# A one-core vision tower whose token-wise work goes from 22 tiles of 108 tokens to 18 tiles of 128, with attention kept in groups of three images

## The chip, the core and the metric

The kernel runs on one core of a Trainium2 chip. The metric is the device time of one execution in microseconds (us), as the median of several runs. The core has a matrix engine (TensorE; PE in the profile, its weight loads PEld), a vector engine (DVE), a scalar engine (ACT), a general engine (GpSimd; POOL) and a queue that only issues transfers (SyncE; SP). Every engine takes its instructions strictly in the order in which the program gives them, and waits at semaphores for the others.

## The reference, cut to what matters

There are 64 images of 96x96 pixels. Each becomes 36 tokens of width D = 192, so there are 2304 tokens. All data are float32.

```python
h = tokens(x) @ W.T + b                                # 64 x 36 x 192, 768 inputs a token
# first block, on n = layernorm(h): 12 heads of 16
q, k = rope(rmsnorm(n @ Wq.T + bq, g)), rope(rmsnorm(n @ Wk.T + bk, g))
v = n @ Wv.T + bv
h = h + (square(q k^T / 16) * causal) v @ Wo.T         # within each image of 36 tokens
# second block, on n = layernorm(h): router over 8 experts, top 2
combine = top2(softmax(n @ Wg.T + bg))
delta = ((n A^T + ba) * combine) Bm^T + combine @ bb   # rank 16 per expert
qkv = n @ Wqkv.T + bqkv + 2 * delta
h = h + softmax(q k^T / 4) v @ Wproj.T + bproj         # within each image
```

Only attention mixes tokens, and only within an image of 36 tokens. Everything else is done token by token.

## The kernel before

**Tiling.** A tile is three images, T = 108 tokens, and the 64 images make TILES = 22 tiles (the last overlaps its neighbour by two images). One tile goes through the whole network: `tokens`, `turn_xn`, `project_qk1`, `project_v1`, `turn_qk1`, `scores1`, `values1`, `output1`, then `turn_x2`, `gate`, `turn_cat`, `project_qk2`, `project_v2`, `scores2`, `turn_s2`, `turn_nm`, `shift`, `values2`, `output2`. The tiles are pipelined: step n of an engine's list does `tokens` for tile n, `values1` for tile n-3, `values2` for tile n-6, and so on, in an order written out by hand in each engine's `step(n)`. One step of PE is the work of one whole tile.

**Attention.** Three heads share a weight load. `split_k1` and `split_k2` on DVE (through `split_heads`, L747) spread the keys of three heads into block form with `hmask`, and ACT copies the queries into `q1` and `q2`. `values1` (L382) and `values2` (L535) need the values of three heads as a block diagonal: head h of image i in partitions h*36 to h*36+35 of `v1x` or `v2x`, at its own column block, and zeros elsewhere. [...] There are three images and three heads, so nine transfers of 36 rows x 64 floats for each.

**Weights.** The weights of q2 and k2 have each group of 48 channels padded to 64, and `project_qk2` (L451 to L453) computes q2 and k2 already transposed: for each of four 128-channel pieces it loads three weight sets of 128 columns and runs 108 tokens against each. `values1` and `values2` load 64 columns a matmul, of which 48 are used.

**SP's list.** In each step SP issues one `load`, then `spread2`, `spread1` and one `store`:

```python
            def step(n):
                if NB <= n < TILES: load(n)
                if runs(n - 8): spread2(n - 8)
                if runs(n - 5): spread1(n - 5)
                if runs(n - 10): store(n - 10)
```

`spread1` of a tile waits for ACT's copy of v1, and `values1` of the same tile waits until the nine transfers have landed. On POOL, `v1x` and `v2x` are zeroed (L950, L951) before the small product `rope` (L953), which waits for a load.

Of the kernel before, what the change touches and what calls it, by code (L numbers as in the profile page):

```python
# [5 lines left out]
def vit_tower(nc, x_tiles, w_tok, b_tok, w_qkv1, w_o1, g_rows, rope_rows, causal_keep, head_rows,  # L6
# [3 lines left out]

    fp32 = mybir.dt.float32
# [5 lines left out]
    TILES, P, CK, T = x_tiles.shape  # L17
    D = w_tok.shape[2]
    DH = 16
# [4 lines left out]
    IMG = T // S  # L24
    CH = 2
    HH = H // (2 * CH)
    PB = P // 2
    CP = 2 * CH
    BLK = HH + 1
    E = 8  # L30
    R = w_lora.shape[0]
    RANK = R // E
    QK = 2 * CH * P
# [5 lines left out]
    NH = 4  # L39

    with ExitStack() as ctx:
# [10 lines left out]
        tok_b = sb("tok_b", [T, D])  # L52
# [5 lines left out]
        qkv2_w0 = sb("qkv2_w0", [P, QK + D])  # L58
        qkv2_w1 = sb("qkv2_w1", [D2 + 1 + E, QK + D])
        lora_sb = sb("lora_sb", [R, QK + D])  # L60
        o2_w = sb("o2_w", [P, CH, D])
        proj_b = sb("proj_b", [T, D])
        ident = sb("ident", [P, P])
        keep = sb("keep", [T, S])
        hmask = sb("hmask", [P, HH])
        shift_in = sb("shift_in", [P, CP, T])
        shift_w = sb("shift_w", [P, CP, T], fp32r)
        sum_w = sb("sum_w", [T, PB])
        g_sb = sb("g_sb", [T, 2 * DH])
        rope_sb = sb("rope_sb", [T, 2 * DH])  # L70
        rope = sb("rope", [T, 2 * DH])
        warm = sb("warm", [T, 1])
        minus_half = sb("minus_half", [T, 2 * H])

        x_sb = sbs("x_sb", [P, CK, T])
        h0 = sbs("h0", [T, D], n=NH)
        stat0 = sbs("stat0", [T, 6])
        mv0 = sbs("mv0", [T, 2])
        var0 = sbs("var0", [T, 1])
        rstd0 = sbs("rstd0", [T, 1])  # L80
        xn = sbs("xn", [T, 2 * P])
        xnT = sbs("xnT", [P, 2, T])
        sq = sbs("sq", [T, 2 * H, DH + 1])
        ms = sbs("ms", [T, 2 * H])
        rms = sbs("rms", [T, 2 * H])
        own = sbs("own", [T, 2 * H, DH])
        other = sbs("other", [T, 2 * H, DH])
        rot = sbs("rot", [T, 2 * H, DH])
        qkr = sbs("qkr", [T, 2 * CP, PB])
        v1 = sbs("v1", [T, HH, PB])  # L90
        v1x = sbs("v1x", [T, IMG, BLK * PB])
        k1 = sbs("k1", [P, CH * IMG, HH, S])
        q1 = sbs("q1", [P, CH, 2, T])
        pat = sbs("pat", [T, CP * IMG, S])
        z1T = sbs("z1T", [P, CH, T])
        h1 = sbs("h1", [T, D])
        h1b = sbs("h1b", [T, D])
        stat1 = sbs("stat1", [T, 6])
        mv1 = sbs("mv1", [T, 2])
        var1 = sbs("var1", [T, 1])  # L100
        rstd1 = sbs("rstd1", [T, 1])
        xc = sbs("xc", [T, 2 * P])
        x2T = sbs("x2T", [P, 2, T])
        nmax = sbs("nmax", [T, 1])
        ex = sbs("ex", [T, 2 * E])
        exsum = sbs("exsum", [T, 1])
        rsum = sbs("rsum", [T, 1])
        top = sbs("top", [T, E])
        top2 = sbs("top2", [T, E])
        rest = sbs("rest", [T, 2 * E])  # L110
        picked = sbs("picked", [T, E])
        hw = sbs("hw", [T, E, RANK])
        catT = sbs("catT", [P, 2, T])
        v2 = sbs("v2", [T, HH, PB])
        v2x = sbs("v2x", [T, IMG, BLK * PB])
        k2 = sbs("k2", [P, CH * IMG, HH, S])
        q2 = sbs("q2", [P, CH, 2, T])
        s2 = sbs("s2", [T, CP, T])
        nm = sbs("nm", [T, H])
        nm2 = sbs("nm2", [T, 2, H], fp32r)  # L120
        nmT = sbs("nmT", [P, T], fp32r)
        prob = sbs("prob", [T, CP, IMG, S])
        rden = sbs("rden", [P, CH, T])
        z2T = sbs("z2T", [P, CH, T])
        out_sb = sbs("out_sb", [T, D])

        banks = [ctx.enter_context(nc.psum_tensor(f"bank{i}", [P, 512], fp32)) for i in range(8)]
        ps_tok = banks[4][0:T, 0:D]
        ps_xnT = banks[3][:, 0:2 * T]
        ps_qk1 = banks[1][0:T, 0:2 * D]  # L130
        ps_v1 = banks[5][0:T, 0:D]
        ps_t1 = banks[5][:, 0:4 * T]
        ps_s1 = banks[5][0:T, 0:4 * T]
        ps_z1 = banks[7][:, 0:CH * T]
        ps_y1 = banks[0][0:T, 0:D]
        ps_x2T = banks[2][:, 0:2 * T]
        ps_gate = banks[2][0:T, 0:R + E]
        ps_cat = banks[1][:, 0:2 * T]
        ps_t2 = banks[0][:, 0:4 * T]
        ps_v2 = banks[3][0:T, 0:D]  # L140
        ps_s2 = banks[6][0:T, 0:4 * T]
        ps_sa = banks[2][0:T, 0:4 * T]
        ps_nmT = banks[3][0:2 * H, 0:T]
        ps_z2 = banks[7][:, 0:CH * T]
        ps_den = banks[7][:, CH * T:2 * CH * T]
        ps_y2 = banks[5][0:T, 0:D]
# [23 lines left out]
        v1_spread = [sem(f"v1_spread{i}") for i in range(NB)]  # L170
        sq_set, ms_set, rms_set = sem("sq_set"), sem("ms_set"), sem("rms_set")
        own_set, other_set, rot_set, qkr_set = sem("own_set"), sem("other_set"), sem("rot_set"), sem("qkr_set")
        t1_done, k1_set, q1_set = sem("t1_done"), sem("k1_set"), sem("q1_set")
# [10 lines left out]
        v2_spread = [sem(f"v2_spread{i}") for i in range(NB)]  # L184
# [7 lines left out]
        ZEROS = 2 * NB + 1  # L192
        PADS = 5 * NB

        def runs(t):
            return 0 <= t < TILES

        def upto(t):

            return min(t + 1, TILES)  # L200
# [5 lines left out]
        def pairs(ap):  # L206
            return ap.rearrange("p (c t) -> p c t", c=CH)

# [3 lines left out]
        def _(sp):  # L212
# [4 lines left out]

            def spread1(t):
                if t == 0:
                    sp.wait_ge(zeros_set, ZEROS)  # L220
                sp.wait_ge(v1_copied, t + 1)
                for i in range(IMG):
                    for h in range(HH):
                        sp.dma_start(v1x[t % NB][h * S:(h + 1) * S, i, h * PB:(h + 1) * PB],
                                     v1[t % NB][i * S:(i + 1) * S, h, :]).then_inc(v1_spread[t % NB], 16)

            def spread2(t):
                if t == 0:
                    sp.wait_ge(zeros_set, ZEROS)
                sp.wait_ge(v2_copied, t + 1)  # L230
                for i in range(IMG):
                    for h in range(HH):
                        sp.dma_start(v2x[t % NB][h * S:(h + 1) * S, i, h * PB:(h + 1) * PB],
                                     v2[t % NB][i * S:(i + 1) * S, h, :]).then_inc(v2_spread[t % NB], 16)
# [22 lines left out]
            sp.dma_start(proj_b[:, :], b_proj.broadcast_to([T, D])).then_inc(last_in, 16)  # L257
# [7 lines left out]
            for n in range(TILES + 10):  # L265
                step(n)
# [4 lines left out]
        def _(pe):  # L271
# [3 lines left out]

            def tokens(t):
                if t >= 1:
                    pe.wait_ge(h0_set, t)
# [8 lines left out]
            def turn_xn(t):  # L287
                if t >= 4:
                    pe.wait_ge(v2_copied, t - 3)
                if not runs(t - 4):  # L290
                    if t >= 5:
                        pe.wait_ge(nmT_copied, t - 4)
                    if t >= 1:
                        pe.wait_ge(xnT_copied, t)
                if t == 0:
                    pe.wait_ge(ident_in, 16)
                pe.wait_ge(xn_set, t + 1)
                for c in range(2):
                    mm = transpose(ps_xnT[:, c * T:(c + 1) * T], xn[t % NB][:, c * P:(c + 1) * P])
                mm.then_inc(xnT_done, 1)  # L300

            def project_qk1(t):
                if t >= 3:
                    pe.wait_ge(cat_copied, t - 2)
                if not runs(t - 3):
                    if t >= 1:
                        pe.wait_ge(sq_set, t)
                    if t >= 1:
                        pe.wait_ge(own_set, t)
                    if t >= 1:  # L310
                        pe.wait_ge(other_set, t)
# [8 lines left out]
            def project_v1(t):  # L320
                if t >= 1:
                    pe.wait_ge(square_set, t)
                if not runs(t - 1):
                    if t >= 1:
                        pe.wait_ge(k1_set, t)
                    if t >= 1:
                        pe.wait_ge(q1_set, t)
                    if t >= 6:
                        pe.wait_ge(out_set, t - 5)
                    if t >= 1:  # L330
                        pe.wait_ge(v1_copied, t)
# [8 lines left out]
            def turn_qk1(t):  # L340
                if t >= 5:
                    pe.wait_ge(out_set, t - 4)
                if not runs(t - 5):
                    pe.wait_ge(v1_copied, t + 1)
                    if t >= 1:
                        pe.wait_ge(square_set, t)
                    if t >= 1:
                        pe.wait_ge(k1_set, t)
                    if t >= 1:
                        pe.wait_ge(q1_set, t)  # L350
# [697 lines left out]
```

## Time and profile before

| | us |
|---|---|
| median of 3 runs | 422.98 (421.96 to 423.62) |
| the profiled execution | 423.61 |
| its span from first to last instruction | 421.8 |
| PE busy | 395.4 (94%) |
| DVE, POOL, ACT busy | 238.3, 157.4, 124.0 |
| mean granted clock of TensorE | 0.953 |

The profile is of one execution. About 1.8 us of its time lie outside the span that the trace covers. A TensorE record is one pass of a matmul: a float32 matmul makes two records, a transpose one. SP's transfers are not in the busy row; the trace shows when SP issues each (a duration on SPq is the time for which SP is occupied by issuing, not the time for which data move).

### The profile page before, as it was taken

The numbers are of one execution on the slowest core, as the hardware profiler recorded it, in microseconds if no ns is written. First come the engines' busy times: TensorE is split into PE (matmuls) and PEld (weight loads), VectorE is DVE, ScalarE is ACT, GpSimd is POOL, SyncE is SP. The second block draws the span as 40 slices with busy tenths as digits, with TensorE's granted clock in tenths as the row PEclk, the third lists the DMA queues.
The fourth block names the chain that finished last, engine by engine and source line by source line (L and its number), as shares of the span: only waits on it lengthen the run. The fifth ranks groups of instructions, "written<-read, shape, count | busy, mean of one in ns | idle before, by whom it ended". The sixth has DMA issues, their size and how long they took to land.

```text
span 421.8 us, 9242 instructions
## 1 busy us (share of the span) xinstructions
PE 395.4 (94%) x3454; PEld 359.2 (85%) x3454; DVE 238.3 (57%) x766; ACT 124.0 (29%) x376; POOL 157.4 (37%) x122
## 2 busy tenths in 40 slices
PE   3869899899999999999999999999999999997983
PEld 2657699798998989989999899898998998997962
DVE  5242666564576555655656457665565576573542
ACT  1011333232422424314133242241431432431220
POOL 4135543433614425245243361442515524620200
PEclk9595999899999999999999999999999999998995
DMA  7621110110101102011011010110000000001000
GB/s 213 216 57 36 36 37 13 46 40 12 49 14 49 49 13 50 20 42 50 15 49 41 22 48 14 50 49 14 17 14 19 18 13 20 18 13 29 5 18 25
DMA packets 27824, 16.35 MB, mean 39 GB/s; under 512 B 20507, under 2 KB 24572, under 8 KB 27782
## 3 DMA queue, kind: packets, MB, share of 16 engines
q1 hardware_dynamic: 26726, 15.26, 14.1%
q10 hardware_dynamic: 1056, 0.52, 0.5%
q8 instruction: 28, 0.46, 0.5%
q14 instruction: 14, 0.11, 0.1%
HBM read 10.28 MB, written 1.82 MB: 29 GB/s over the span
## 4 chain that ended last, share of the span: by engine, by line
PE 86%; DMA 5%; issue 4%; SPq 2%; DVE 1%; ACT 1%; POOL 1%; DVEq 0%; POOLq 0%
PE bank L283 10%; PE bank L382 8%; PE bank L274 7%; PE bank L535 6%; PE bank L366 6%; PE bank L483 6%; PE bank L452 4%; PE bank L453 4%; PE bank L451 4%; DMA x_sb<-in_x_tiles 4%; PE bank L316 4%; PE bank L551 4%; PE bank L400 4%; PE bank L317 3%; PE bank L528 3%
## 5 line engine op out<-in xcount | busy, mean ns | idle before, releaser
L921 POOL TENSOR_TENSOR rms<-ms,minus_half 108x24 f32<-108x24 f32 x22 | 91.9, 4178 | 3.2 <-DVE ms L709 3.2
L747 DVE TENSOR_TENSOR k<-bank,hmask 128x648 f32<-128x648 f32 x44 | 36.6, 833 | 44.1 <-PE bank L274 40.9
L283 PEld LDWEIGHTS bank<-tok_w,x_sb 128*108 128x108 f32 x264 | 47.0, 187 | 16.7 <-issue 9.2
L283 PE MATMUL bank<-tok_w,x_sb 128*108 128x192 f32 x264 | 51.4, 348 | 8.5 <-DMA x_sb<-in_x_tiles 4.5
L830 DVE TENSOR_REDUCE nm<-bank 108x12 f32<-108x432 f32 x22 | 13.4, 608 | 73.1 <-PE bank L274 73.1
L916 POOL TENSOR_TENSOR rstd<-var,minus_half 108x1 f32<-108x1 f32 x22 | 11.9, 541 | 107.8 <-DVE var L775 107.8
L928 POOL TENSOR_TENSOR pat<-pat,keep 108x432 f32<-108x432 f32 x22 | 24.3, 1103 | 63.0 <-ACT pat L606 63.0
L382 PEld LDWEIGHTS bank<-pat,v1x 108*64 108x64 f32 x528 | 33.6, 215 | 9.6 <-issue 9.6
L382 PE MATMUL bank<-pat,v1x 108*64 108x36 f32 x528 | 36.0, 291 | 4.0 <-issue 3.7
L644 ACT CAST nmT<-bank 24x108 fp32r<-24x108 f32 x22 | 5.2, 238 | 113.6 <-PE bank L274 113.6
L844 DVE RECIPROCAL rden<-bank 128x216 f32<-128x216 f32 x22 | 32.7, 1485 | 6.3 <-PE bank L535 6.0
L535 PEld LDWEIGHTS bank<-prob,v2x 108*64 108x64 f32 x528 | 35.0, 213 | 1.0
L453 PE MATMUL bank<-catT,lora_sb 128*128 128x108 f32 x176 | 34.0, 275 | 0.0
L451 PE MATMUL bank<-x2T,qkv_w 128*128 128x108 f32 x176 | 34.0, 275 | 0.0
L452 PE MATMUL bank<-catT,qkv_w 73*128 73x108 f32 x176 | 34.0, 275 | 0.0
L535 PE MATMUL bank<-prob,v2x 108*64 108x36 f32 x528 | 33.5, 280 | 0.0
L911 POOL TENSOR_TENSOR rstd<-var,minus_half 108x1 f32<-108x1 f32 x22 | 13.3, 603 | 53.3 <-DVE var L699 53.3
L366 PE MATMUL bank<-q,k 128*108 128x72 f32 x264 | 29.4, 261 | 1.8 <-ACT q L601 1.8
L366 PEld LDWEIGHTS bank<-q,k 128*108 128x108 f32 x264 | 27.2, 177 | 2.2 <-DVE k L747 2.0
L483 PEld LDWEIGHTS bank<-q,k 128*108 128x108 f32 x264 | 28.2, 174 | 0.6 <-issue 0.6
L483 PE MATMUL bank<-q,k 128*108 128x72 f32 x264 | 28.0, 255 | 0.4 <-ACT q L635 0.4
L451 PEld LDWEIGHTS bank<-x2T,qkv_w 128*128 128x128 f32 x176 | 26.7, 192 | 0.0
(105 smaller groups left out, 777.6 us busy)
## 6 DMA issues: line engine op xcount, KB each, us to landing
x_sb<-in_x_tiles SPq DMA_DIRECT2D x21, 324.0 KB, 3.1
v1x<-v SPq DMA_DIRECT2D x198, 9.0 KB
v2x<-v SPq DMA_DIRECT2D x198, 9.0 KB
out_h<-out_sb SPq DMA_DIRECT2D x22, 81.0 KB
tok_w<-in_w_tok SPq DMA_DIRECT2D x3, 192.0 KB, 3.4
o_w<-in_w_o SPq DMA_DIRECT2D x2, 192.0 KB, 8.2
qkv_w<-in_w_qkv SPq DMA_DIRECT2D x1, 352.0 KB
lora_sb<-in_w_lora SPq DMA_DIRECT2D x1, 352.0 KB
```

Of the source, the lines that this page charges most:

```text
L274: return nc.tensor.transpose(dst, src, ident[0:n, 0:n])
L283: mm = nc.tensor.matmul(ps_tok, x_sb[t % NB][:, c, :], tok_w[:, c, :], start=(c == 0), stop=(c == CK - 1))
L366: mm = nc.tensor.matmul(dst[:, c, :, at], keys[:, c * IMG + i, :], q1[t % NB][:, c, :, at], start=True, stop=True)
L382: mm = nc.tensor.matmul(ps_z1[half * PB:(half + 1) * PB, c * T + i * S:c * T + (i + 1) * S], v1x[t % NB][:, i, cp::CP], pat[t % NB][:, cp ...
L451: nc.tensor.matmul(dst, qkv2_w0[:, c], x2T[t % NB][:, 0, :], start=True, stop=False)
L452: nc.tensor.matmul(dst, qkv2_w1[:, c], catT[t % NB][0:D2 + 1 + E, 0, :], start=False, stop=False)
L453: mm = nc.tensor.matmul(dst, lora_sb[:, c], catT[t % NB][:, 1, :], start=False, stop=True)
L483: mm = nc.tensor.matmul(dst[:, c, :, at], keys[:, c * IMG + i, :], q2[t % NB][:, c, :, at], start=(c == 0 and i == 0), stop=False, skip_gr ...
L535: mm = nc.tensor.matmul(ps_z2[half * PB:(half + 1) * PB, c * T + i * S:c * T + (i + 1) * S], v2x[t % NB][:, i, cp::CP], prob[t % NB][:, cp ...
L747: return nc.vector.tensor_tensor(dst, src.rearrange("p (b j) -> p b j", j=S).unsqueeze(2).broadcast_to([P, CH * IMG, HH, S]), hmask[:, :]. ...
L844: nc.vector.reciprocal(rden[t % NB][:, :, :], pairs(ps_den)).then_inc(rden_set, 1)
L921: nc.gpsimd.tensor_tensor(rms[t % NB][:, :], ms[t % NB][:, :], minus_half[:, :], ALU.pow)\
```

## The change

- **Token-wise work** is cut in TILES = 18 tiles of 128 tokens, whatever images these belong to. 64 x 36 is 18 x 128, so nothing is computed twice.
- **Attention** runs over NG = 22 groups: 20 of three images and 2 of two images. `q1`, `k1T`, `q2`, `k2T`, `z1T` and `z2T` become rings over tokens, from which a group takes its images and in which a tile takes its 128 tokens; writes that cross a ring's end are cut in two.
- Work follows three calls: `front(n, op)` runs a tile's op at step FRONT_STEP, `back(n, op)` at BACK_STEP, `group(n, op)` runs a group's. Tile work is thus in 18 of 22 steps. PE's pipeline gets deeper: `values2` and `output2` come 9 steps after `tokens` (6 and 7 before).
- **Spreading.** A 128-token tile holds whole images and pieces of images. `spread1` and `spread2` issue three transfers (one a head) for each image or piece. An image cut by a tile's end is moved in two pieces. The tiles have 4 or 5 images or pieces, 80 in all, so 12 or 15 transfers a tile and 240 for each of v1 and v2; of these 144 move 36 rows and 96 move 4 to 32 rows. There were 198 of 36 rows.
- **Values** load 48 weight columns a matmul instead of 64.
- **q2 and k2** are projected token-major in three matmuls of 384 columns (`project_qk2`), copied to `qk2` by ACT, and transposed by four transposes (`turn_qk2`); ACT then fills `q2` and `k2T`. `split_k2` and `split_k1` read the rings in SBUF in two instructions instead of one.
- On POOL, `rope` comes before the zeroing (eight buffers of 576 columns; before, six of 768).

The diff, cut to its core:

```diff
+    GROUPS = [(3 * i, 3) for i in range(IMAGES // 3 - 1)] + [(IMAGES - 4, 2), (IMAGES - 2, 2)]
+    FRONT_STEP = [min(g for g in range(NG) if span(g)[0] + span(g)[1] > P * t) for t in range(TILES)]
+    BACK_STEP = [group_of(P * t + P - 1) for t in range(TILES)]
+    def images_of(t):
+        found = []
+        for m in range(P * t // S, (P * t + P - 1) // S + 1):
+            first, last = max(m * S, P * t), min((m + 1) * S, P * t + P)
+            found.append((m, first - m * S, first - P * t, last - first))
+        return found
...
             def spread1(t):
                 sp.wait_ge(v1_copied, t + 1)
-                for i in range(IMG):
+                for m, j, row, count in images_of(t):
+                    g = group_of(m * S)
+                    if g >= NV:
+                        sp.wait_ge(z1_done, g - NV + 1)
                     for h in range(HH):
-                        sp.dma_start(v1x[t % NB][h * S:(h + 1) * S, i, h * PB:(h + 1) * PB],
-                                     v1[t % NB][i * S:(i + 1) * S, h, :]).then_inc(v1_spread[t % NB], 16)
+                        sp.dma_start(v1x[g % NV][h * S + j:h * S + j + count, m - GROUPS[g][0], h * PB:(h + 1) * PB],
+                                     v1[t % NW][row:row + count, h, :]).then_inc(v1_spread[g % NV], 16)
...
             def step(n):
-                if NB <= n < TILES: load(n)
-                if runs(n - 8): spread2(n - 8)
-                if runs(n - 5): spread1(n - 5)
-                if runs(n - 10): store(n - 10)
+                front(n, load_next)
+                front(n - 2, spread1)
+                back(n - 9, store)
+                back(n - 5, spread2)
...
             def project_qk2(t):
-                for m in range(2 * CH):
-                    dst, c = ps_t2[:, m * T:(m + 1) * T], slice(m * P, (m + 1) * P)
-                    nc.tensor.matmul(dst, qkv2_w0[:, c], x2T[t % NB][:, 0, :], start=True, stop=False)
-                    nc.tensor.matmul(dst, qkv2_w1[:, c], catT[t % NB][0:D2 + 1 + E, 0, :], start=False, stop=False)
-                    mm = nc.tensor.matmul(dst, lora_sb[:, c], catT[t % NB][:, 1, :], start=False, stop=True)
+                c = slice(0, 2 * D)
+                nc.tensor.matmul(ps_qk2, x2T[t % NB][:, 0, :], qkv2_w0[:, c], start=True, stop=False)
+                nc.tensor.matmul(ps_qk2, catT[t % NB][0:D2 + 1 + E, 0, :], qkv2_w1[:, c],
+                                 start=False, stop=False)
+                nc.tensor.matmul(ps_qk2, catT[t % NB][:, 1, :], lora_sb[:, c],
+                                 start=False, stop=True).then_inc(qk2_done, 1)
+            def turn_qk2(t):
+                for m in range(2 * CH):
+                    mm = transpose(ps_t2[:, m * P:(m + 1) * P], qk2[t % NB][:, m * C:(m + 1) * C])
...
+            def step(n):
+                back(n - 27, project_qk2)
+                group(n - 31, values2)
+                front(n - 22, tokens)
+                group(n - 30, turn_nm)
+                back(n - 26, turn_x2)
+                back(n - 27, turn_qk2)
+                group(n - 25, scores1)
+                group(n - 30, shift)
+                back(n - 26, gate)
+                front(n - 23, turn_xn)
+                front(n - 24, project_v1)
+                back(n - 27, project_v2)
+                back(n - 31, output2)
+                front(n - 23, project_qk1)
+                group(n - 25, values1)
+                group(n - 29, scores2)
+                back(n - 26, turn_cat)
+                back(n - 25, output1)
+                front(n - 24, turn_qk1)
+                group(n - 29, turn_s2)
```

How SP's list looks in the middle of the program. Before, one step of SP and the start of the next (the shape is rows x floats, the number behind a name is the buffer):

```order
L233 DMA v2x<-v_0 36x64 x9
L224 DMA v1x<-v_0 36x64 x9
L238 DMA out_h<-out_sb 108x192
L216 DMA x_sb<-in_x_tiles 128x648
L233 DMA v2x<-v_1 36x64 x9
```

After, one step of SP:

```order
L286 DMA x_sb<-in_x_tiles 128x768
L302 DMA v1x<-v_2 16x64 x3
L302 DMA v1x<-v_2 36x64 x9
L302 DMA v1x<-v_2 4x64 x3
L319 DMA out_h<-out_sb 128x192
L314 DMA v2x<-v_2 24x64 x3
L314 DMA v2x<-v_2 36x64 x6
L314 DMA v2x<-v_2 32x64 x3
```

The step now has 27 spreading transfers where each had 18, and v1's stand ahead of v2's.

PE's list from the transposes of `turn_s2` to the first scores, before (twelve matmuls of `project_qk2`, four sets of the three shown, stand between the tokens and the next transposes; one set is printed here):

```order
L528 MATMUL bank<-prob,sum_w 64x216 x2
L535 MATMUL bank<-prob,v2x 64x36 x12
L316 MATMUL bank<-qkv_w,xnT 108x384
L317 MATMUL bank<-qkv_w,xnT 108x384
L283 MATMUL bank<-tok_w,x_sb 108x192 x6
L274 MATMUL bank<-ident,nm_0 24x108
L274 MATMUL bank<-ident,qkr 128x108 x4
L451 MATMUL bank<-x2T,qkv_w 128x108
L452 MATMUL bank<-catT,qkv_w 128x108
L453 MATMUL bank<-catT,lora_sb 128x108
```

After, the same place:

```order
L510 MATMUL bank<-qkv_w,x2T 128x384
L511 MATMUL bank<-qkv_w,catT 128x384
L513 MATMUL bank<-lora_sb,catT 128x384
L596 MATMUL bank<-prob,sum_w 64x216 x2
L602 MATMUL bank<-prob,v2x 48x36 x12
L369 MATMUL bank<-tok_w,x_sb 128x192 x6
L355 MATMUL bank<-ident,nm_1 24x108
L355 MATMUL bank<-ident,xc 128x128 x2
L355 MATMUL bank<-ident,qk_2 96x128 x4
L432 MATMUL bank<-q,k_0 108x2x36 x6
```

The twelve matmuls of 108 columns have become three of 384, with four transposes behind the tokens; the values' matmuls write 48 rows instead of 64.

## Rows read from the trace of the kernel before

**Rows 1.** The page's head and part 1: busy us, share, records.
```profile
span 421.8 us, 9242 instructions
PE 395.4 (94%) x3454; PEld 359.2 (85%) x3454; DVE 238.3 (57%) x766; ACT 124.0 (29%) x376; POOL 157.4 (37%) x122
```

**Rows 2.** Windows: stretch, its length, busy of each engine, clock, DMA share, GB/s.
```profile
180.00:220.00 40.00, 40.00 (x375) 36.81 (x375) 23.11 (x76) 12.96 (x40) 17.78 (x11) 1.00 0.16 40
```

**Rows 3.** Chain that ended last, one step: start, us, work.
```profile
200.00 0.83 PE bank L551 x4
200.83 0.74 PE bank L274 x8
...
202.23 0.52 PE bank L528 x4
202.74 1.35 PE bank L535 x24
...
204.91 0.65 PE bank L317 x2
...
207.98 0.22 PE bank L451 x2
...
210.84 0.34 PE bank L514 x4
211.18 1.15 PE bank L366 x12
...
215.60 1.56 PE bank L382 x24
217.17 0.83 PE bank L551 x4
```

**Rows 4.** Timeline of SP's queue: start, us, line, transfers.
```profile
215.72 6.80 SPq L233 DMA_DIRECT2D v2x<-v  x9
222.57 6.77 SPq L224 DMA_DIRECT2D v1x<-v  x9
229.38 0.54 SPq L238 DMA_DIRECT2D out_h<-out_sb  x1
229.97 0.36 SPq L216 DMA_DIRECT2D x_sb<-in_x_tiles  x1
232.89 2.27 SPq L233 DMA_DIRECT2D v2x<-v  x3
```

**Rows 5.** Instructions by tile or line: ns of one (min/median/max), first and last start.
```profile
L224 SPq DMA_DIRECT2D v1x<-v x198: 713/714/1432, 23.0 to 379.8; - x198
L950 POOL MEMSET v1x<- x3: 738/739/739, 0.8 to 3.5; 108x768 f32 x3
...
L238 SPq DMA_DIRECT2D out_h<-out_sb x22: 303/537/547, 109.2 to 419.8; - x22
...
L252 SPq DMA_DIRECT2D qkv_w<-in_w_qkv x1: 305/305/305, 8.3 to 8.3; - x1
```

**Rows 6.** SP's timeline in the fill.
```profile
23.02 6.89 SPq L224 DMA_DIRECT2D v1x<-v  x9
...
62.10 7.37 SPq L233 DMA_DIRECT2D v2x<-v  x9
```

**Rows 7.** POOL's timeline at the start, with the idle time before.
```profile
12.07 0.25 POOL L953 TENSOR_TENSOR rope<-rope_sb,g_sb 108x32 f32<-108x32 f32 x1 [7.17 <-DMA rope_sb<-in_rope_rows]
```

**Rows 8.** PE's timeline in the drain.
```profile
396.88 1.51 PE L535 MATMUL bank<-prob,v2x 108*64 108x36 f32 x24
...
405.92 1.52 PE L535 MATMUL bank<-prob,v2x 108*64 108x36 f32 x24
...
414.07 1.60 PE L535 MATMUL bank<-prob,v2x 108*64 108x36 f32 x24
```

**Rows 9.** Windows around a short idle of PE, columns as in rows 2.
```profile
379.70:382.40 2.70, 0.49 (x9) 0.52 (x10) 0.44 (x2) 0.74 (x2) 0.00 (x0) 1.00 0.16 43
382.40:385.80 3.40, 3.40 (x29) 3.18 (x28) 0.00 (x0) 0.63 (x2) 0.00 (x0) 0.50 0.10 18
```

More of the change, by code:

```diff
@@ L38, in vit_tower, with span, group_of, fronts @@
     NB = 3
-    NH = 4
+    NH = 6
+    NV = 4
+    NW = 4
+    QRING = 16 * S
+    ZRING = 6 * P
+    GROUPS = [(3 * i, 3) for i in range(IMAGES // 3 - 1)] + [(IMAGES - 4, 2), (IMAGES - 2, 2)]
+    NG = len(GROUPS)
+    def span(g):
+        return GROUPS[g][0] * S, GROUPS[g][1] * S
+    def group_of(token):
+        return sum(1 for first, _ in GROUPS if first * S <= token) - 1
+    FRONT_STEP = [min(g for g in range(NG) if span(g)[0] + span(g)[1] > P * t) for t in range(TILES)]
+    BACK_STEP = [group_of(P * t + P - 1) for t in range(TILES)]
+    def fronts(n):
+        return sum(1 for m in FRONT_STEP if m <= n)
+    def backs(n):
+        return sum(1 for m in BACK_STEP if m <= n)
+    def groups(n):
+        return min(max(n + 1, 0), NG)
+    def front(n, op):
+        if n in FRONT_STEP:
+            op(FRONT_STEP.index(n))
+    def back(n, op):
+        if n in BACK_STEP:
+            op(BACK_STEP.index(n))
+    def group(n, op):
+        if 0 <= n < NG:
+            op(n)
+    def pieces(first, count, ring):
+        at = first % ring
+        head = min(count, ring - at)
+        return [(at, 0, head)] + ([(0, head, count - head)] if head < count else [])
+    def images_of(t):
[4 more added lines that the diff above has]
+        return found
+    SPREAD = []
+    for g in range(NG):
+        parts = sum(1 for t in range(TILES) for m, _, _, _ in images_of(t) if group_of(m * S) == g)
+        SPREAD.append(16 * HH * parts + (SPREAD[g - NV] if g >= NV else 0))
     with ExitStack() as ctx:
@@ L287, in turn_xn @@
             def turn_xn(t):
[L288 to L294, printed above, removed]
+                n = FRONT_STEP[t]
+                after(other_set, fronts(n - 1))
+                after(xnT_copied, fronts(n - 1))
                 if t == 0:
@@ L340, in turn_qk1 @@
             def turn_qk1(t):
[L341 to L350, printed above, removed]
+                n = FRONT_STEP[t]
+                after(q2_set, backs(n - 3))
@@ L531, in values2 @@
-                for i in range(IMG):
+                    nc.tensor.matmul(ps_z2[half * PB:(half + 1) * PB, CH * n * S:2 * CH * n * S], sum_w[:, :],
+                                     rows[:, :, half, :], start=True, stop=True)
+                for i in range(n):
                     for c in range(CH):
@@ L613, in copy_x2T, with copy_z1 @@
+            def copy_z1(g):
+                act.wait_ge(z1_done, g + 1)
+                first, n = span(g)
+                old = (first + n - 1 - ZRING) // P
+                if old >= 0:
+                    act.wait_ge(y1_done, old + 1)
+                z = pairs(ps_z1[:, 0:CH * n])
+                for at, off, count in pieces(first, n, ZRING):
+                    op = copy(z1T[:, :, at:at + count], z[:, :, off:off + count])
+                op.then_inc(z1_copied, 1)
             def copy_x2T(t):
@@ L677, in _ @@
             act.wait_ge(pads_set, PADS)
-            for n in range(TILES + 5):
+            for n in range(NG + 17):
                 step(n)
@@ new lines, in divide @@
+            def divide(g):
+                dve.wait_ge(rden_set, g + 1)
+                first, n = span(g)
+                old = (first + n - 1 - ZRING) // P
+                if old >= 0:
+                    dve.wait_ge(y2_done, old + 1)
+                z = pairs(ps_z2[:, 0:CH * n])
+                for at, off, count in pieces(first, n, ZRING):
+                    op = nc.vector.tensor_tensor(z2T[:, :, at:at + count], z[:, :, off:off + count],
+                                                 rden[g % NB][:, :, off:off + count], ALU.mult)
+                op.then_inc(z2_set, 1)
```

856 lines of the change are left out of this document (439 added, 417 removed).

## The prediction, on record before the changed kernel was run

> **What bounds the kernel now.** I read four views, in this order. The busy row puts PE first, busy in 94% of the span, with DVE at 57%, POOL at 37% and ACT at 29% [rows 1]. The windows show how this looks in the middle: PE is busy for 40 of 40 us at full clock [rows 2]. The chain that ended last then gives the price of a step: `output2` (L551) starts at 200.00 and again at 217.17, with nothing but PE between, so one step of one 108-token tile is 17.17 us [rows 3]. 22 steps are 378 us of a span of 421.8; the other 44 us are the fill and the drain of the pipeline. The last view is the one that matters for this change: the timeline of SP's queue. In the same step SP issues nine transfers for v2 from 215.72 to 222.52, nine for v1 from 222.57 to 229.34, a store and a load, and is done at 230.33; it starts again at 232.89 [rows 4]. So SP, which is in no busy row, works 14.6 us of each 17.17. Its rate is 6.81 us (222.57 to 229.38) for nine, 0.757 us from one transfer's start to the next. PE is the bound, but SP is only 2.6 us behind it.
>
> **What PE saves.** I split the 17.17 us. A group's part is both scores (1.15 each), both values (1.56 and 1.35), the sums (0.52), `shift` (0.34), and five transposes at 0.74 / 8 = 0.0925 (0.46): 6.5 us. The tile's part is the remaining 10.6 [rows 3].
> - `project_qk2` was twelve matmuls of 0.22, 2.67 us. It becomes three of 384 columns, of which L317 shows one at 0.65, plus four transposes of some 0.1: 2.35, so 0.3 less [rows 3].
> - The transposes move 128 columns instead of 108; at most 10 x 0.0925 x 20/108 = 0.17 more [rows 3]. In the matmuls of 192 and 384 columns the tokens are the side that is loaded, and 20 more columns of load lie under the matmul of the one before; I take that as free. A tile: 10.5.
> - 48 instead of 64 weight columns in the values: between nothing and a quarter of 2.91, 0.73. I take the quarter, as a weight load is what these short matmuls have most of. A group of three: 5.8; of two: 3.9.
>
> PE after: 18 x 10.5 + 20 x 5.8 + 2 x 3.9 = 313 us, against 378. By PE alone this is 65 us less, 14.2 a step. DVE (10.8 us a step now) and POOL (7.2) get 18 instead of 22 tile parts; ACT (5.6) gains some 2 us a tile for three copies. None comes near 14.2 [rows 1].
>
> **What SP gains.** 480 spreading transfers instead of 396. The price of a transfer of 36 rows is known: its 198 issues have minimum 713 and median 714 ns [rows 5], 0.757 with the gap. The price of a cut one, 4 to 32 rows, no row shows; 192 of the 480 are cut. Upper bound: the same 0.757. Lower bound: the cheapest issues of the queue, 0.303 to 0.305, with the gap 0.35 [rows 5]. Which end? The cheap ones move more rows (a store of 108 rows, a load of 73) than the dear one (36), so rows do not set the price; what sets the dear one apart is that both of its sides are in SBUF, and a cut one is of that kind. I take 0.757. Then SP has 480 x 0.757 = 363 us of spreading against PE's 313, and SP becomes the bound.
>
> At this place a rule of the Trainium skill speaks the other way. The transfer engines are used for a share of 0.16 only [rows 2]. By the Trainium skill, Perfetto Trace Analysis, DMA Optimizations, cutting transfers may help when the DMA engines are mostly idle; then SP's additions would be free and the sum PE's, the first rival below. The same page (What "DMA-bound" means) names the other case, an issuing sequencer whose track is solid with transfers; here that track is 85% full, and which case it is depends on the price above.
>
> **The sum.**
> - Start: 26. The first spread starts at 23.0 now [rows 6]. POOL does `rope` first, which waits until 12.07 for its load [rows 7], and only then zeroes eight buffers of 576 columns, 0.74 x 576 / 768 = 0.55 each [rows 5], 4.4 us. The first `power0`, `turn_xn` and all behind move. Between 0 and 5 us; I take 3.
> - Steps 2 to 5: 46. Spread2 starts now three steps behind the first spread1, 39.1 us later [rows 6], 13 us a step. It now comes four steps behind. Bounds: 54 transfers at 0.757, 41 us, and 4 x 13, 52. SP reaches step 6 at 72.
> - SP steps 6 to 23: 399 transfers x 0.757 = 302; 12 stores at 0.58; 9 loads at 0.40; some 120 waits more at 0.03 (6.80 with a wait, 6.77 without [rows 4]): 316 us, 17.6 a step, to 388. Does SP run through? PE asks in step s+1 at `values1` for what spread1 issued in step s. Ahead of that place in the order stand `project_v1`, `project_v2` and `output2` of step s+1, so all that SP waits for in its next round is done by then: PE waits, SP does not.
> - The end: 46. Spread1 of step 22 is done 21 us before 388, at 367. That lets PE into the rest of step 23 (7) and steps 24 to 30. Steps of the drain take 9.0 and 8.2 us now, and from the last `values2` to the end 7.7 [rows 8]. Three steps with tile work (10, 11, 11), three almost without (7, 7, 6), and the last (8): 67, to 434.
>
> The span is 434 to 435 against 421.8. The profiled execution lasts 423.6, 1.8 more than its span, and lies 0.6 above the median of 422.98. **Predicted: 436 us**, 3% slower. The range of this case alone is 424 to 450, from the bounds of start (5), steps 2 to 5 (11) and the drain (some 8).
>
> What is hidden: PE's 65 us, behind SP. The cover in a step with 27 to 30 transfers is 21 to 23 us of SP over 16.3 of PE. In the light steps, with 12 transfers (SP steps 8, 11, 17), SP catches up what it is behind.
>
> **The rivals.**
> 1. *Cut transfers are cheap, and PE stays the bound* (the other side). 40% of the 453 transfers up to step 23 are cut, 181. Each 0.1 us off their price is 18 us. At 0.68 the kernels are equal; that is the point where it decides. At 0.5 SP needs 270 us for steps 6 to 23, 15 a step, and PE's own 14.4 plus small waits between its stages take over: 67 + 18 x 14.4 + 60 for the seven last steps + 10 for such waits, about 393. For it: a piece has half the rows on average. Against: 73 and 108 rows issue faster than 36 [rows 5]. 0.25 for all below 0.67, half of it near 393.
> 2. *Equal.* A price of 0.67 to 0.70, or start and drain on the short side: 421 to 425. 0.07.
> 3. *The clock makes PE worse than SP.* After an idle of about 2.2 us the granted clock was 0.50 for 3.4 us, which costs 1.7 [rows 9]. In SP-bound steps PE idles 5 us, and one such dip is inside these 5. If the clock were at half for half of each step, PE would need 16.3 + 8 = 24 us in the eleven full steps against SP's 21.3: 30 us more, 466. It limits itself, since a slower PE idles less. 0.05.
> 4. My forecast, SP as the bound with cut transfers at 0.70 to 0.76: 0.63.
>
> **How the numbers follow.** About 0.5% (2 us) is what a measurement of this kernel can tell from no change. Faster: 0.25. Same: 0.07. Slower: 0.63 + 0.05 = 0.68. The range 400 to 450 leaves out the PE-bound half of rival 1 (0.12) and the clock case with the far ends (0.07).
>
> **What would show it.** If right: SP's timeline without a gap from about 70 to 390 us, a cut transfer's issue at about 714 ns, PE idle before `values1` by a transfer `v1x<-v` in most steps, PE busy about 315 to 340 us, and granted clock dips behind these waits. Wrong if issues of 4 to 32 rows last clearly under 0.6 us, or if SP waits for ACT's copies in the middle (then PE bounds), or if `values2` waits for `v2x` in the drain (then the end is later than 434).

## The result, and the profile after

| | before | after |
|---|---|---|
| median of the timed runs, same chip | 423.3 us (4 runs) | 429.3 us (4 runs) |
| profiled execution, its span | 423.6, 421.8 | 429.2, 427.4 |
| PE busy, records | 395.4, 3454 | 358.8, 2866 |

The changed kernel is slower: ratio 1.012, 95% interval 1.008 to 1.016. Forecast were 436 us, that is 3%. The time lies in the range; the mechanism is the one forecast, its size is about twice too large. PE lost 37 us of busy time and 588 TensorE records, and nothing of it reached the end. Ratios go by the faster executions of each kernel: of the four of experiment 8 one took 541.8 us, where the others took 377, at a mean granted clock of 0.55, and it is the one that was profiled, so no view of that kernel is shown. First the page after: head, busy row and the chain that ended last, by engine.

```profile
span 427.4 us, 8442 instructions
PE 358.8 (84%) x2866; PEld 305.8 (72%) x2866; DVE 221.8 (52%) x702; ACT 137.1 (32%) x396; POOL 136.3 (32%) x108
...
PE 41%; SPq 40%; POOL 4%; issue 4%; DMA 4%; DVE 2%; ACT 1%; ACTq 0%
```

Beside [rows 1], PE falls from 94% to 84% of the span. The busy row still has PE on top. The chain shows more: SP's queue, which has no row among the busy engines, now carries 40% of it. In the kernel before it carried 2%:

```profile
PE 86%; DMA 5%; issue 4%; SPq 2%; DVE 1%; ACT 1%; POOL 1%; DVEq 0%; POOLq 0%
```

The costliest waits of PE and its weight loads, with total, times and longest, show where PE stands still:

```profile
PEld bank L448 <- issue: 55.7, 22, 10.4
...
PE bank L448 <- DMA v1x<-v: 43.0, 10, 10.1
```

L448 is `values1`: PE waits there 43 us in ten waits for a spreading transfer. SP's timeline (start, us, line, transfers) is where [rows 4, 6] go on:

```profile
26.32 9.17 SPq L302 DMA_DIRECT2D v1x<-v  x12
...
58.16 20.98 SPq L302 DMA_DIRECT2D v1x<-v  x27
79.24 9.52 SPq L314 DMA_DIRECT2D v2x<-v  x12
...
186.04 11.16 SPq L314 DMA_DIRECT2D v2x<-v  x15
197.25 0.52 SPq L286 DMA_DIRECT2D x_sb<-in_x_tiles  x1
197.88 11.79 SPq L302 DMA_DIRECT2D v1x<-v  x15
209.71 0.44 SPq L319 DMA_DIRECT2D out_h<-out_sb  x1
...
357.39 9.04 SPq L302 DMA_DIRECT2D v1x<-v  x12
366.47 0.52 SPq L319 DMA_DIRECT2D out_h<-out_sb  x1
...
378.91 9.50 SPq L314 DMA_DIRECT2D v2x<-v  x12
...
401.36 9.14 SPq L314 DMA_DIRECT2D v2x<-v  x12
410.55 15.09 SPq L319 DMA_DIRECT2D out_h<-out_sb  x3
```

Where no row is left out, each begins within 0.15 us of the end of the one before. Where a step took SP 17.17 us with 2.6 us of rest in it [rows 4], there is next to no rest left from 58 to 410: the waits that the profile lists for SP in this stretch add up to 3.6 us. The drain on PE (start, us, line, matmuls, and in brackets the idle time before):

```profile
363.25 0.94 PE L448 MATMUL bank<-pat,v1x 108*48 108x36 f32 x16 [10.09 <-DMA v1x<-v]
364.12 2.44 PE L551 MATMUL bank<-q,k 96*108 96x72 f32 x12
...
408.65 1.24 PE L602 MATMUL bank<-prob,v2x 108*48 108x36 f32 x24
...
416.24 0.88 PE L602 MATMUL bank<-prob,v2x 108*48 108x36 f32 x16
...
420.79 0.88 PE L602 MATMUL bank<-prob,v2x 108*48 108x36 f32 x16
```

PE's last wait for a transfer ends at 363.25. From there it needs 64.2 us to the end. What the waits do to the clock stands in the windows (length, busy of PE, PEld, DVE, ACT, POOL, granted clock, DMA share, GB/s): 1.00 in a stretch without a wait, about half in one around and behind a wait of 5.8 us (its PE line stands first).

```profile
130.37 1.31 PE L448 MATMUL bank<-pat,v1x 108*48 108x36 f32 x24 [5.81 <-DMA v1x<-v]
...
182.32:197.17 14.85, 14.85 (x139) 13.31 (x137) 8.97 (x32) 6.11 (x19) 4.22 (x5) 1.00 0.08 17
129.20:136.00 6.80, 5.63 (x44) 5.44 (x45) 0.55 (x2) 0.92 (x3) 0.00 (x0) 0.51 0.06 12
...
357.90:381.80 23.90, 18.54 (x126) 16.83 (x127) 8.44 (x27) 3.78 (x11) 2.08 (x3) 0.50 0.08 18
```

### The profile page after: what moved, and what is told of

Its sections match the earlier page's. It is cut to its first block, busy times and chain, and to the rows that moved or that the text cites. A ratio compares the mean times of both kernels' runs of the same rounds, so it can differ in the third digit from the quotient of the medians.

```text
span 427.4 us, 8442 instructions
## 1 busy us (share of the span) xinstructions
PE 358.8 (84%) x2866; PEld 305.8 (72%) x2866; DVE 221.8 (52%) x702; ACT 137.1 (32%) x396; POOL 136.3 (32%) x108
## 2 busy tenths in 40 slices
DMA packets 27742, 15.93 MB, mean 37 GB/s; under 512 B 20843, under 2 KB 25004, under 8 KB 27702
## 4 chain that ended last, share of the span: by engine, by line
PE 41%; SPq 40%; POOL 4%; issue 4%; DMA 4%; DVE 2%; ACT 1%; ACTq 0%
SPq L302 21%; SPq L314 18%; PE bank L551 6%; PE bank L355 6%; PE bank L448 5%; DMA v1x<-v 4%; PE bank L369 4%; PE bank L602 3%; PE bank L463 3%; POOL rms L1054 2%; PE bank L596 2%; PE bank L615 2%; PE bank L510 2%; PE bank L511 2%; PE bank L513 2%
## 5 line engine op out<-in xcount | busy, mean ns | idle before, releaser
L1054 POOL TENSOR_TENSOR rms<-ms,minus_half 128x24 f32<-128x24 f32 x18 | 76.6, 4258 | 3.8 <-DVE ms L828 3.8
L448 PE MATMUL bank<-pat,v1x 108*48 108x36 f32 x512 | 27.6, 266 | 44.9 <-DMA v1x<-v 43.0
L448 PEld LDWEIGHTS bank<-pat,v1x 108*48 108x48 f32 x512 | 25.3, 185 | 55.7 <-issue 55.7
L369 PE MATMUL bank<-tok_w,x_sb 128*128 128x192 f32 x216 | 45.0, 363 | 7.1 <-DMA tok_w<-in_w_tok 5.9
L369 PEld LDWEIGHTS bank<-tok_w,x_sb 128*128 128x128 f32 x216 | 39.7, 212 | 9.9 <-DMA x_sb<-in_x_tiles 4.1
L972 DVE RECIPROCAL rden<-bank 128x216 f32<-128x216 f32 (+1 forms) x22 | 32.2, 1464 | 17.2 <-PE bank L602 17.2
L551 PE MATMUL bank<-q,k 96*108 96x72 f32 x256 | 37.6, 311 | 2.0 <-DVE k L868 1.2
L551 PEld LDWEIGHTS bank<-q,k 96*108 96x108 f32 x256 | 34.1, 220 | 3.5 <-ACT prob L764 1.4
L432 PE MATMUL bank<-q,k 96*108 96x72 f32 x256 | 28.1, 260 | 0.2 <-DVE k L868 0.2
L602 PEld LDWEIGHTS bank<-prob,v2x 108*48 108x48 f32 x512 | 26.8, 184 | 1.5
L432 PEld LDWEIGHTS bank<-q,k 96*108 96x108 f32 x256 | 27.0, 178 | 0.9 <-issue 0.8
L602 PE MATMUL bank<-prob,v2x 108*48 108x36 f32 x512 | 25.6, 256 | 0.0
```

The lines of the kernel that those rows point to most:

```text
L369: mm = nc.tensor.matmul(ps_tok, x_sb[t % NB][:, c, :], tok_w[:, c, :], start=(c == 0), stop=(c == CK - 1))
L432: mm = nc.tensor.matmul(dst[:, c, :, i * S:(i + 1) * S], k1[g % NB][:, c, i, :], q1[:, c, :, at:at + S], start=True, stop=True)
L448: mm = nc.tensor.matmul(ps_z1[half * PB:half * PB + HH * DH, (c * n + i) * S:(c * n + i + 1) * S], v1x[g % NV][:, i, cp::CP], pat[g % NB][ ...
L551: mm = nc.tensor.matmul(dst[:, c, :, i * S:(i + 1) * S], k2[g % NB][:, c, i, :], q2[:, c, :, at:at + S], start=(c == 0 and i == 0), stop=F ...
L602: mm = nc.tensor.matmul(ps_z2[half * PB:half * PB + HH * DH, (c * n + i) * S:(c * n + i + 1) * S], v2x[g % NV][:, i, cp::CP], prob[g % NB] ...
L972: nc.vector.reciprocal(rden[g % NB][:, :, 0:n], pairs(ps_z2[:, CH * n:2 * CH * n])).then_inc(rden_set, 1)
```

## The experiments

Every ratio is to the kernel before on the same chip (424.3 to 424.6 us in all of them).

**1. A third of the transfers left out.** In the changed kernel the transfers of the third head are not issued for either value, so the attention output is incomplete.

```
-                    for h in range(HH):
+                    for h in range(2):
                         sp.dma_start(v1x[...], v1[...])   # and v2x
```

> The changed kernel, in which the spreading of the third head's values is left out (so that head's values are missing from the output): 320 transfers instead of 480, all else the same. If SP's issuing sets the pace (theory 1): SP falls to 320 x 0.735 = 235 us of spreading, below PE's 313, PE becomes the bound, and the time is 390 to 402 us; the waits of PE at values1 for v1x are gone. If PE's own new order and its deeper pipeline hold it, and SP's list is full only because it follows (theory 2): 420 to 429 us, PE's idle time elsewhere.

Measured: 369.4 us, ratio 0.872 (0.867 to 0.877). That is 60 us below the changed kernel, with the same PE program, and all of PE's waits for `v1x` are gone; now SP waits for ScalarE's copies (total, times, longest):

```profile
SPq L302 <- ACT v L663: 37.7, 12, 7.6
```

So the 160 transfers held the kernel up, by their issuing or by their landing; experiment 2 tells which. The time is 21 us below even the lower end that I gave for a PE-bound kernel. Where my 393 went wrong is worked out in the next section.

**2. The third head of v2 issued by ScalarE.** All work is done; one transfer stands behind each of five operations of ScalarE in a step.

```
 spread2:           -for h in range(HH):   +for h in range(HH - 1):
+                        act.dma_start(v2x[g % NV][h * S + j:h * S + j + count, ...], v2[...])   # h = HH - 1
```

> The changed kernel with all of its work; the 80 transfers of v2's third head are issued from ACT's queue, one behind each of five ACT operations a step, instead of from SP's. Theory 1: SP has 400 transfers, 14.5 us a step where PE needs 14.4, so the two are level: 398 to 410 us, a part of it lost because an issue of 0.6 to 0.75 us stands ahead of ACT's copies. Theory 2: no faster than 425 us, as nothing of PE's is taken away and ACT gets 57 us more.

Measured: 385.6 us, ratio 0.910 (0.903 to 0.916), 12 us below the range I gave, which was built on the same step of PE as my 393. It is faster than either kernel, with the same transfers, the same bytes and the same PE program as the changed one. What was short was the issuing of SP, neither the transfer engines nor the landing. Waits for `v1x` fall from 43.0 us to

```profile
PE bank L448 <- DMA v1x<-v: 8.5, 6, 3.1
```

**3. The kernel before with the cut alone.** The middle image of each tile is moved as 20 and 16 rows, 24 transfers a step instead of 18; nothing else changes.

```
-                for i in range(IMG):
+                for i, j, count in [(0, 0, S), (1, 0, 20), (1, 20, 16), (2, 0, S)]:
```

> The kernel before, in which only the middle image of each tile is moved in two pieces of 20 and 16 rows: 24 spreading transfers a step instead of 18, the same bytes, no other change. Theory 1 with the prices of the changed kernel's trace (0.707 us for 20 rows, 0.588 for 16, 0.714 for 36, each with 0.042 of gap): SP needs 12 x 0.757 + 6 x 0.75 + 6 x 0.63 + 1.0 = 18.4 us a step against PE's 17.17, so 20 to 28 us more: 443 to 451 us. If SP's issuing were hidden whatever its length (theory 2): 423 us.

Measured: 469.7 us, ratio 1.106 (1.097 to 1.114): 45 us for the same bytes in more pieces, the sign and cause of the first theory, and 19 us more than the upper end I gave. One step of SP (columns as before):

```profile
216.07 8.88 SPq L233 DMA_DIRECT2D v2x<-v  x12
224.99 8.71 SPq L224 DMA_DIRECT2D v1x<-v  x12
233.75 0.54 SPq L238 DMA_DIRECT2D out_h<-out_sb  x1
234.33 0.36 SPq L216 DMA_DIRECT2D x_sb<-in_x_tiles  x1
234.74 8.74 SPq L233 DMA_DIRECT2D v2x<-v  x12
```

That step is 18.7 us, without a rest, where the kernel before had 2.6 us of rest [rows 4]. From the first v2 spread at 61.87 to the 20th at 424.34 the 19 steps are 19.08 on average, 362.5 us; thirteen issues of 1 to 1.7 us in the whole run make 0.4 of that. In the kernel before the same stretch takes 319.1 us (62.10 to 381.17), 16.79 a step, as its last steps are shorter than 17.17. So 43 of the 46 us of span lie there and 3 in the rest of the drain. My range missed both ends of this difference: 18.4 for 19.08 (13 us), and 17.17 for 16.79 (7 us).

**4. The kernel before with 48 weight columns alone.**

```
-    BLK = HH + 1
+    BLK = HH          # and the z destinations are 48 rows, with the bank zeroed once
```

> The kernel before with one part of the change alone: the values' matmuls load 48 weight columns instead of 64. In the changed kernel 24 such matmul records take 1.25 us (values1) and 1.10 (values2) at full clock, where the kernel before has 1.56 and 1.35: 0.56 us less a step. PE is the bound there and SP has 2.6 us of slack a step, so all of it should show: 22 x 0.56 = 12 us, 411 us. If the shorter rows come from the new order around them and not from the 48 columns: 421 to 424.

Measured: 414.5 us, ratio 0.980 (0.972 to 0.988), span 410.0. In a kernel that PE bounds, this part of the change is worth 9.8 us by the medians and 11.8 by the spans (I had expected 12). A full step takes 16.49 us where it took 17.17 [rows 3] (`output2` in the chain: start, us):

```profile
212.13 0.83 PE bank L551 x4
...
228.62 0.83 PE bank L551 x4
```

That is 0.68 a step; I had taken 0.73. Part of 22 x 0.68 = 15 is lost at the start, as the first v2 spread begins at 64.6 instead of 62.1.

**5. The changed kernel with 64 weight columns.** The mirror image: the same part taken out of the kernel that SP bounds.

```
-        v1x = sbs("v1x", [KEYS, 3, HH * PB], n=NV)
+        v1x = sbs("v1x", [KEYS, 3, CP * PB], n=NV)     # and v2x; 64 destination rows
```

> The changed kernel with the 64 weight columns of the kernel before in both values (buffers of 768 columns again). It costs PE 20 x 0.5 = 10 to 12 us in all (the same edit the other way was worth 11.8 us in the kernel before). Theory (SP's queue sets the pace, PE's savings are hidden): only what lies in the start (1.5 us more zeroing) and in the seven last steps (7 x 0.5) is seen, 430 to 435. Rival (PE is partly the bound): 438 to 442.

Measured: 431.9 us, ratio 1.018 (1.014 to 1.023), and the profiled span is the same 427.5. The busy row:

```profile
PE 377.4 (88%) x2866; PEld 323.7 (76%) x2866; DVE 220.3 (52%) x702; ACT 137.3 (32%) x396; POOL 137.0 (32%) x108
```

PE works 18.6 us more than in the changed kernel, and the time moves by 2.6 at most. So 48 columns are worth 10 to 12 us in one kernel and next to nothing in the other.

**6. Zeroing first.** GpSimd zeroes the value buffers before `rope`.

```
+            for i in range(NV):
+                nc.gpsimd.memset(v1x[i][:, :, :], 0.0)...      # and v2x
             pool.wait_ge(consts_in, 16 * 2)
             nc.gpsimd.tensor_tensor(rope[...], ...)
```

> The changed kernel with one edit: GpSimd zeroes the eight value buffers before it computes the rope table, not after. Theory: the first spread (26.3 us in the changed kernel, 23.0 in the one before) is late because the zeroing, and with it the normalisation behind it, waits for the rope rows; since SP's queue then runs without a gap to the end, all of the gain stays: first spread at about 23.3, time about 426. Rival: the first spread is set by the loads and the first values projection; first spread stays at 26, time 429.

Measured: ratio 0.987 (0.980 to 0.993), which rests on the three lowest of ten runs (416.8, 418.0 and 422.9 us); all ten lie between 416.8 and 428.3 with a median of 423.8, and the profiled span is 421.8 (427.4 in the changed kernel). The gain is 5.5 us by the medians of all runs and by the profile, and about 11 by the ratios; its size is known no better. In the profile the first spread starts 4.8 us earlier (at 21.5, where I had expected 23.3), and the last v2 spread 8.3 us:

```profile
21.53 9.16 SPq L302 DMA_DIRECT2D v1x<-v  x12
...
393.04 9.14 SPq L314 DMA_DIRECT2D v2x<-v  x12
```

The order on GpSimd costs nearly the upper bound of 5 that I had, not 3, and the gain is not lost on the way: PE's last wait for a transfer ends 8.0 us earlier (355.30). It had grown, as slow single issues took 3 us less here than in the changed kernel; the rest to the end then took 66.5 us instead of 64.2, at a granted clock of 0.65 instead of 0.69.

**7. The last tile's images in the opposite order.** Only the first spread of tile 17 changes: the pieces of group 20 come last of its 12 transfers, not first.

```
-                for m, j, row, count in images_of(t):
+                for m, j, row, count in images_of(t)[::-1 if t == TILES - 1 else 1]:
```

> The changed kernel with one edit: the four images of the last tile are issued in the opposite order by the first spread, so that those of group 20 come last of the 12 transfers instead of first. In the changed kernel the values of group 20 start at 363.3, 3.1 us before the tile's last transfer (SP's issues run to 366.4). Theory (the drain begins when the group's own pieces have landed, not when the tile's last transfer has): values1 of group 20 starts about 4 us later, at 367 to 368, and the end moves by the same, 431 to 434. Rival (the drain is set by something else, such as SP's second spreads, which run to 410): start later, end unchanged, 429.

Measured: 435.6 us, ratio 1.026 (1.020 to 1.031), span 431.8 (+4.4). PE at the same place:

```profile
366.42 0.94 PE L448 MATMUL bank<-pat,v1x 108*48 108x36 f32 x16 [13.62 <-DMA v1x<-v]
```

The spread starts at 356.06 here and at 357.39 in the changed kernel. From its start to `values1` it is 10.4 us instead of 5.9, 4.5 more: the drain begins when the group's own pieces have landed. That the end moves by just as much (4.4) is chance: `values1` starts 3.2 us later than in the changed kernel, and from there to the end it is 65.4 us instead of 64.2. By the medians the kernel is 6.3 us slower, and its time lies just above the 431 to 434 that I gave.

**8. Both third heads issued by ScalarE**, with v1's behind five more of its operations, and **9.** the same with the zeroing first.

```
+                front(n - 12, third1(i))      # v1, besides  back(n - 15, third(i))  for v2
```

> The changed kernel, all its work done, with the third head's transfers of both values issued from ScalarE's queue, one behind each of ScalarE's other operations: 160 issues of some 0.7 us (112 us) on an engine that is busy for 137, and SP is left with 320. Theory (issue on one queue was the bound, PE is the next): SP needs about 14 us a step less a third, PE-bound, 368 to 378. Rival (ScalarE is late with its copies once it issues up to ten transfers a step): 386 or more, with PE waiting for ACT.

> The kernel in which ScalarE's queue takes the third head of both spreads (377.4 us), with the value buffers zeroed first. In the changed kernel the zeroing first brought the first spread from 26.3 to 21.5 and the span down by 5.6. Theory (the start is a term of its own, before any bound): 371 to 374. Rival (PE sets the pace now and the early start runs into PE's own fill): 376 to 378. The profile is to show that with the queues relieved PE waits for v1x under 10 us in all and is busy for over 90% of the span.

Measured: 377.4 us, ratio 0.888 (0.885 to 0.892), and 371.3 us, ratio 0.876 (0.870 to 0.881). The second is the fastest kernel that does all the work: 12% under the kernel before and 14% under the changed one. PE is the bound again. A window of the second (columns as above), and its longest waits of SP and of PE:

```profile
182.00:222.00 40.00, 39.36 (x349) 34.04 (x349) 27.15 (x81) 15.70 (x43) 19.96 (x13) 1.00 0.15 36
```

```profile
SPq L302 <- ACT v L663: 37.9, 13, 8.2
...
PE bank L369 <- DMA x_sb<-in_x_tiles: 6.6, 3, 4.0
PE bank L355 <- ACT s L782: 3.6, 7, 0.7
```

Now SP waits for ScalarE's copies and no single wait of PE is above 4 us: the sign that I had named for a PE-bound kernel. The rival (ScalarE too late) fell: its 160 issues of 0.73 us fit between its other operations. The 6 us between the two kernels agree with the start term.

**10. v1's third head issued by GpSimd** on semaphores of its own, v2's by ScalarE.

```
+                        nc.gpsimd.dma_start(v1x[...], v1[...]).then_inc(v1_third[g % NV], 16)
```

> The changed kernel, all its work done, with v2's third head issued from ScalarE's queue and v1's third head from GpSimd's, counted on semaphores of their own. Theory: as for the kernel in which ScalarE takes both (377), 368 to 380, if an issue costs GpSimd about 1 us or less. Rival: GpSimd's issues are much dearer than 1 us or land late; PE then waits for v1x, or VectorE for rstd, 386 or more.

Measured: 377.6 us, ratio 0.890 (0.884 to 0.895), the same as with ScalarE. GpSimd's issues, by line:

```profile
L1097 POOL DMA_DIRECT2D v1x<-v x80: 505/559/746, 28.3 to 305.5; - x80
```

**11. The price by rows.** The kernel before, its middle image cut into k and 36-k rows, k changing with the tile.

```
+                cut = CUTS[t % len(CUTS)]        # 1 to 15, 17, 18
+                for i, j, count in [(0, 0, S), (1, 0, cut), (1, cut, S - cut), (2, 0, S)]:
```

> The kernel before, its middle image cut into k and 36-k rows, with k from 1 to 18 (without 16) by tile: the trace gives the issue time of nearly every row count from 1 to 35. Known so far: 4, 16 and 32 rows 0.585 to 0.60 us, 8 rows 0.643, 10 or 20 rows 0.71, 12, 24 or 36 rows 0.714, 28 rows 0.746. Theory D (what counts is the largest divisor of the rows that is not over 16, and it is cheap where it divides 16): the primes 17, 19, 23, 29 and 31 about 0.59, like 1 and 2 rows; 3, 5, 7, 9, 11, 13 and 15 about 0.70 to 0.75, and so 21, 22, 25, 26, 27, 30, 33, 35. Rival D2 (the price grows with the divisor, 16 apart): 3, 5, 7 rows about 0.6 and 13, 15 rows 0.73 to 0.76. Rival R (rows themselves): 17 to 31 rows all 0.71 to 0.75, 1 to 7 rows cheapest. Time about 470, as with 20+16.

Measured: 470.3 us (one run), as with 20 + 16. The medians of SP's issues, sorted by the largest divisor (not above 16) of the number of rows, worked out from 528 issues of the trace by their place in SP's list:

```
divisor  rows               us      divisor  rows        us
1        1 17 19 23 29 31   0.573   9        9 18 27     0.698
2        2 34               0.586   10       10          0.717
3        3                  0.640   11       11 22 33    0.735
4        4                  0.600   12       12 24 36    0.714
5        5 25               0.677   13       13 26       0.748
6        6                  0.672   14       14 28       0.762
7        7 21 35            0.698   15       15 30       0.787
8        8                  0.640   16       32          0.585
```

31 rows are issued in 0.57 us and 30 in 0.79, so theory R (rows) fell. The divisor orders nearly all of it, but with divisors 3 to 9 the issues are cheaper (0.64 to 0.70) than the 0.70 to 0.75 of theory D: price grows with the divisor, and 4, 8 and 16 lie below their neighbours. That is the direction of D2, with steps larger than it said and an exception for powers of two. One row count does not fit: 35 rows take 0.78, 0.73 and 0.69 us for the three heads, where 7 and 21 rows take 0.69; I have no reason for it.

By the Trainium skill, DMA: Bandwidth & Descriptors, Why a DMA increments its semaphore by 16 and not by 1, a transfer from SP is spread over the largest number of engines up to 16 that divides the row count, and SP itself adds the rest of the 16 increments. The measured order goes by the same divisor: 0.573 us at 1, 0.787 at 15, and 0.585 at 16, where nothing is left to add. Why the price falls at 4 and 8 too no run shows.

## Why the prediction was right or wrong, step by step

| step | forecast | measured |
|---|---|---|
| first v1 spread | 26 | 26.3 |
| SP reaches step 6 | 72 | 69.7 |
| SP ends step 23 | 388 | 388.4 |
| first spread of step 22 lets PE on | 367 | 363.3 |
| rest of step 23, steps 24 to 30 | 67 | 64.2 |
| span | 434 | 427.4 |

- **SP as the next bound: right, shown.** Taking issues off SP gives 9 to 13% against the kernel before (experiments 1, 2, 8, 9, 10); adding them to the kernel before costs 11% (3). PE's own saving is real where PE bounds (4) and hidden where SP does (5).
- **The start: right as a sum, wrong in its parts.** The order on GpSimd costs 4.8 us, not 3 (6); without it the first spread starts at 21.5, not 23.
- **The price of a cut transfer: mis-sized, and made good by something else.** I took 0.757 with the gap for all. The cut ones measure 0.66 + 0.04 = 0.70 on average by the medians of their row counts, and 36 rows stay at 0.757, as in [rows 5]. My reason was wrong: that both sides are in SBUF does not set the price within the kind, the divisor does (11). With 0.70 steps 6 to 23 would have come out some 8 us shorter. Nine spreading issues of 1.0 to 1.7 us, a load of 1.42 and a store of 1.14 took that back, 7.8 us above the medians of their kinds, and smaller deviations 3 more: 318.6 measured against 316. That SP ended at 388.4, as forecast, is luck.
- **The end: the step that failed.** It is two terms. I let PE go on when the tile's last transfer was done, at 367. `values1` asks only for its group's pieces, which are the first six of twelve: 363.25. Experiment 7 shows this term, 4.5 us, on its own. Then come 64.2 us instead of 67. Single steps were off both ways: step 24 took 12.8 us instead of 10, at the granted clock of 0.50 in the window 357.9 to 381.8; the rest of step 23 and steps 25, 26, 29 and 30 took 5.3, 10.4, 9.1, 4.6 and 7.1 instead of 7, 11, 11, 6 and 8. The two terms make the 6.6 us by which the span was forecast too long.
- **Equal at a price of 0.68 for a cut one**: measured 0.70, just above, and a kernel just slower. From my 436, 181 cut transfers at 0.055 less give 426, the slow issues up to 388 (9.3 us, with one of 2.1 us in step 3) 435, and the two terms of the end 429.
- **Rival 1's time, 393: wrong by 24 us.** Its own terms add up to 396, not 393. (Its 270 us for SP counts 181 cut transfers in steps 6 to 23, where 162 of them stand; with these it is 274.) Experiment 1 stands in for that kernel. It reaches the values of step 6 at 67.1 (I had 67), and from `values2` of step 24 to the end it takes 58.0 (60). Between them lie 242, where I had 18 x 14.4 + 10 = 269. The distance is 17.3 steps, not 18 (10 us), a step is 14.0 on average, not 14.4 (7 us), and the 10 us of small waits between PE's stages did not exist. PE alone was 313 us in my sum, 14.2 a step: that average was good, though a full step measures 15.3 there and not the 10.5 + 5.8 = 16.3 of my split.
- **Rival 3, the clock**: in the 4 us behind each of the six waits of 4.9 us and more the granted clock is 0.50, behind two of 2.6 and 2.7 us it is 0.74 and 0.79. In mid-kernel SP hides that: PE still waits 43 us in all. It does show in the drain, in the 12.8 us of step 24.
- **The signs that I had named.** SP ran through, and neither ScalarE's copies in the middle nor `v2x` in the drain held anything up. Three signs came out otherwise. PE waits for `v1x` in 10 of 22 steps, not in most. PE is busy for 358.8 us, not 315 to 340; with nearly the same PE program at a granted clock of 0.948 it is 338.4 (experiment 1), so about 20 us of the difference is work at the lower clock. Cut transfers are issued in 0.585 to 0.748 us by row count, not at 714 ns; those of 16 and 32 rows are below the 0.6 that I had called a sign of being wrong, and the average of 0.66 was still too dear for PE to become the bound.

What stays open: why single issues take 1 to 2 us. The kernel before has ten spreading issues of this kind too (5 us above the median price, but there SP had rest to hide them), the kernel of experiment 3 thirteen (8 us), and no run tells their cause apart.

## What to carry to other kernels

Before work is taken from the busiest engine, look at the queue that issues the transfers: it stands in no busy row, and one that was 85% full became the bound here with 21% more transfers. Count issues, not bytes: the change moves no more bytes than before (15.93 MB, 16.35 before) in more spreading transfers, 480 for 396. When a queue is full, move issues to engines with idle time, here 160 of 480 to ScalarE for 11%, and 12% with the zeroing first; only then did PE's savings show.

## What the runs showed of the hardware

- **Issue time on SP between SBUF buffers** goes by the divisor of the row count more than by rows: 0.571 us for 17 to 31 prime rows, 0.585 for 32, 0.714 for 36, 0.787 for 15 or 30 (experiment 11). By these medians, an estimate: an image of 32 rows instead of 36 would be 18% cheaper to issue.
- **ScalarE issues while it computes.** In experiment 9 its 160 issues take 0.73 us each in the median, 115.4 us in all, of which 49.8 lie beside its own operations. These lose little: busy 140.7 us against 137.1 in the changed kernel.
- **GpSimd issues such a transfer in 0.56 us** (experiment 10), less than SP's 0.714, but it counts as busy time there: 179.3 us against 136.3 in the changed kernel.
- By the Trainium skill, Perfetto Trace Analysis, DMA Optimizations, it may help to balance transfers over the engines that can issue them when issuing is the bottleneck. The runs agree: ratios 0.910 and 0.888 with 80 and then 160 transfers moved to ScalarE.
- By the Trainium skill, Perfetto Trace Analysis, DMA Optimizations, splitting transfers may let the task complete sooner when the transfer engines are mostly idle. Here it did the opposite: ratio 1.106 in experiment 3, with these engines used for 0.13 of the stretch from 180 to 220 us.
